# Merging two arrays of expert sums at the fifth tile from the end in place of after the twelfth tile

### Which function is being tuned?

```python
topv, topi = jax.lax.top_k(logits, TOP_K)          # TOP_K = 4, 16 experts
w = jax.nn.softmax(topv, axis=-1)
hidden = jax.nn.gelu(jnp.einsum('bld,efd->blef', x, w1) + b1, approximate=False)
exp_out = jnp.einsum('blef,edf->bled', hidden, w2) + b2
sel = jnp.take_along_axis(exp_out, topi[..., None], axis=2)
fused = jnp.sum(w[..., None] * sel, axis=2)
...
h = h + _L0_ffn_ref(_layernorm(h, axis=-1), ...)
```

### What does the change do?

The number of tiles is also stored less five (LAST), as a second element of used_i. On GpSimd the tiles up to that number (0 to 19 here) alternate between out and odd_sum; each of them waits for the landing of the tile two before it. Then both arrays' adds are waited for, the DMA that adds odd_sum to out is issued, and the last five tiles (20 to 24) add into out in one chain behind it, on one semaphore. The buffer of each of these five is picked by up to six conditions on a register, and retired is not counted any more in that part, as nothing waits for it there. VectorE has one more instruction of one element.

```diff
+LAST = 5
...
-        used_i = sb("used_i", [1, 1], i32)
+        used_i = sb("used_i", [1, 2], i32)
...
-            def add_rows(i, k):
-                to = who_id[:, k:k + 1] if isinstance(i, int) and i < FIRST else xg[:, k, AT_TOK:ROW_W].bitcast(u32)
-                odd = isinstance(i, int) and i % 2 == 1
+            def add_rows(k, to, sums, landed):
                 pool.indirect_dma_start(
-                    out=(odd_sum if odd else out)[:, :], out_offset=bass.IndirectOffsetOnAxis(ap=to, axis=0),
-                    in_=ysb[:, k, :], in_offset=None, compute_op=ALU.add).then_inc(added[1 if odd else 0], 16)
+                    out=sums[:, :], out_offset=bass.IndirectOffsetOnAxis(ap=to, axis=0),
+                    in_=ysb[:, k, :], in_offset=None, compute_op=ALU.add).then_inc(landed, 16)
...
-                add_rows(i, i % RING)
-            for j in range(2):
-                pool.wait_ge(added[j], 16 * (SPLIT // 2))
-                pool.sem_inc(retired, 1)
-            pool.dma_start(out[0:TOK, :], odd_sum[0:TOK, :], accum_op=ALU.add, max_dma_last_dim=4608).then_inc(merged, 16)
-            pool.wait_ge(merged, 16)
+                add_rows(i % RING, who_id[:, i:i + 1] if i < FIRST else token(i % RING), (out, odd_sum)[i % 2], added[i % 2])
             pool.wait_ge(tables_ready, 1)
-            used = pool.value_load(used_i[0:1, 0:1], min_val=SURE_TILES, max_val=TILES)
+            early = pool.value_load(used_i[0:1, 1:2], min_val=SURE_TILES - LAST, max_val=TILES - LAST)
+            odd = pool.snap(early // 2)
+            even = pool.snap((early + 1) // 2)
             with pool.Fori(SPLIT // RING, (TILES + SLACK) // RING) as r:
                 for pair in range(0, RING, 2):
-                    with pool.If(r * RING + pair < used):
+                    with pool.If(r * RING + pair < early):
                         for k in range(pair, pair + 2):
-
-                            with pool.If(r * RING + k < used):
-                                pool.wait_ge(y_ready, r * RING + k + 1)
-                            with pool.If(r * RING + k < used):
-                                add_rows(r * RING + k, k)
-                                pool.wait_ge(added[0], 16 * (r * RING + k + 1 - SPLIT // 2))
+                            i = r * RING + k
+                            with pool.If(i < early):
+                                pool.wait_ge(added[k % 2], 16 * (r * (RING // 2) + k // 2))
                                 pool.sem_inc(retired, 1)
+                                pool.wait_ge(y_ready, i + 1)
+                            with pool.If(i < early):
+                                add_rows(k, token(k), (out, odd_sum)[k % 2], added[k % 2])
+            pool.wait_ge(added[0], even * 16)
+            pool.wait_ge(added[1], odd * 16)
+            pool.sem_inc(retired, 2)
+            pool.dma_start(out[0:TOK, :], odd_sum[0:TOK, :], accum_op=ALU.add, max_dma_last_dim=4608).then_inc(last_added, 16)
+            for j in range(LAST):
+                i = pool.snap(early + j)
+                place = pool.snap(i - i // RING * RING)
+                pool.wait_ge(last_added, 16 * (j + 1))
+                pool.wait_ge(y_ready, i + 1)
+                for k in range(RING):
+                    with pool.If(place == k):
+                        add_rows(k, token(k), out, last_added)
+            pool.wait_ge(last_added, 16 * (LAST + 1))
...
-            V.tensor_scalar(used_i[:, :], oend[0:1, E - 1:E], float(E), None, ALU.add).then_inc(tables_ready, 1)
+            V.tensor_scalar(used_i[:, 0:1], oend[0:1, E - 1:E], float(E), None, ALU.add)
+            V.tensor_scalar(used_i[:, 1:2], oend[0:1, E - 1:E], float(E - LAST), None, ALU.add).then_inc(tables_ready, 1)
```

More of the change, by code:

```diff
@@ L331, in build @@
         added = [sem(f"added{j}") for j in range(2)]
-        retired, odd_blank, merged = sem("retired"), sem("odd_blank"), sem("merged")
+        retired, odd_blank, last_added = sem("retired"), sem("odd_blank"), sem("last_added")
         block = ctx.enter_context(nc.Block())
@@ L567, in _, with token @@
             pool.wait_ge(out_blank, 16)
-            def add_rows(i, k):
-                to = who_id[:, k:k + 1] if isinstance(i, int) and i < FIRST else xg[:, k, AT_TOK:ROW_W].bitcast(u32)
-                odd = isinstance(i, int) and i % 2 == 1
+            def add_rows(k, to, sums, landed):
                 pool.indirect_dma_start(
-                    out=(odd_sum if odd else out)[:, :], out_offset=bass.IndirectOffsetOnAxis(ap=to, axis=0),
-                    in_=ysb[:, k, :], in_offset=None, compute_op=ALU.add).then_inc(added[1 if odd else 0], 16)
+                    out=sums[:, :], out_offset=bass.IndirectOffsetOnAxis(ap=to, axis=0),
+                    in_=ysb[:, k, :], in_offset=None, compute_op=ALU.add).then_inc(landed, 16)
+            def token(k):
+                return xg[:, k, AT_TOK:ROW_W].bitcast(u32)
             pool.wait_ge(odd_blank, 16 * (ROW_TILES + 1))
```

### What did one profiled run look like?

The page is one execution under the profiler, slowest core; times in us unless marked ns, Lnnn a source line. Parts: engine busy times, 40 slices in busy tenths (PEclk is TensorE's granted clock), DMA queues, the critical chain, the costliest instruction groups (busy, mean ns, idle before and its releaser), DMA issues.

```text
span 298.2 us, 6264 instructions
## 1 busy us (share of the span) xinstructions
PE 273.3 (92%) x2060; PEld 247.6 (83%) x2060; DVE 119.2 (40%) x379; ACT 92.4 (31%) x282; POOL 105.9 (36%) x118
## 2 busy tenths in 40 slices
PE   8998879999777999999999999999999999999920
PEld 8886768777656899999999999999999999999910
DVE  4899784668866654112222222222222222222200
ACT  3005424554411313333333333333333333333300
POOL 4278924924175577322222222210222222223230
PEclk9999999999975599999999999999999999999985
DMA  6975999999999676899999999999769999872120
GB/s 237 397 236 185 292 301 280 284 341 387 388 402 400 216 224 245 229 333 375 375 376 371 375 374 374 375 372 323 272 157 358 276 315 337 262 237 28 25 23 13
DMA packets 50868, 84.74 MB, mean 284 GB/s; under 512 B 3200, under 2 KB 22464, under 8 KB 50720
## 3 DMA queue, kind: packets, MB, share of 16 engines
q1 hardware_dynamic: 45120, 76.64, 75.0%
q0 software_dynamic: 4784, 6.71, 11.4%
q10 hardware_dynamic: 944, 1.13, 1.1%
HBM read 65.73 MB, written 19.33 MB: 285 GB/s over the span
## 4 chain that ended last, share of the span: by engine, by line
PE 34%; DMA 32%; issue 17%; DVE 7%; POOL 3%; POOLq 1%; ACT 1%; SPq 1%; DVEq 0%; ACTq 0%
DMA out<-space 23%; PE ps L1460 8%; PE ps L1473 7%; DMA space<-in_x_tok 3%; DMA out<-odd_sum 3%; DMA odd_sum<-space 3%; PE ps L1234 2%; PE ps L1244 2%; PE ps L1280 2%; PE ps L1305 2%; PE ps L1406 2%; PE ps L1328 2%; PE ps L1293 2%; POOL out L572 2%; DVE stats L784 1%
## 5 line engine op out<-in xcount | busy, mean ns | idle before, releaser
L1460 PEld LDWEIGHTS ps<-space,wslots 128*128 128x128 f32 x544 | 65.6, 198 | 0.9
L1460 PE MATMUL ps<-space,wslots 128*128 128x128 f32 x544 | 65.9, 281 | 0.0
L744 ACT ACTIVATE space<-ps,wslots 128x128 f32<-128x128 f32 x136 | 38.9, 369 | 85.7 <-PE ps L1460 85.7
L1473 PE MATMUL ps<-wslots,space 128*128 128x256 f32 x272 | 61.5, 379 | 0.0
L572 POOL DMA_INDIRECT out<-space x17 | 26.4, 1554 | 91.2 <-issue 68.5
L1473 PEld LDWEIGHTS ps<-wslots,space 128*128 128x128 f32 x272 | 50.4, 190 | 6.1
L1091 DVE COPY space<-ps 128x256 f32<-128x256 f32 x24 | 10.2, 425 | 72.1 <-PE ps L1449 72.1
L744 ACT ACTIVATE space<-ps,kspace 128x128 f32<-128x128 f32 x64 | 18.3, 368 | 39.7 <-PE ps L1460 39.7
L1460 PEld LDWEIGHTS ps<-space,kspace 128*128 128x128 f32 x256 | 29.8, 192 | 0.4
L1460 PE MATMUL ps<-space,kspace 128*128 128x128 f32 x256 | 29.9, 275 | 0.0
L1473 PE MATMUL ps<-kspace,space 128*128 128x256 f32 x128 | 29.0, 379 | 0.0
(11 more groups left out here) (174 smaller groups left out, 316.6 us busy)
## 6 DMA issues: line engine op xcount, KB each, us to landing
wslots<-in_w1exp SPq DMA_DIRECT2D x17, 1028.0 KB, 11.1
wslots<-in_w2exp SPq DMA_DIRECT2D x17, 1024.0 KB, 13.2
x_sorted<-blank SPq DMA_DIRECT2D x1, 10600.0 KB, 41.0
kspace<-in_w1exp SPq DMA_DIRECT2D x8, 1028.0 KB, 10.6
kspace<-in_w2exp SPq DMA_DIRECT2D x8, 1024.0 KB, 13.4
space<-x_sorted SPq DMA_DIRECT2D x21, 132.5 KB, 10.6
vspace<-in_b SPq DMA_DIRECT2D x1, 2048.0 KB, 11.9
space<-in_x_dim SPq DMA_DIRECT2D x5, 384.0 KB, 8.7
```

The source lines that it names most:

```text
L744: o = A.activation(hid[:, k % 2, fc, :], ps[:, 2 * (k % 2) + half, f * P:(f + 1) * P], ACT.Gelu, bias=wslot(k)[:, b1_at(fc):b1_at(fc) + 1])
L1460: o = mm(ps[:, 2 * (k % 2) + half, f * P:(f + 1) * P], wslot(k)[:, w1_at(c, fc):w1_at(c, fc) + P], xgT[:, k % 2, c, :], start=(c == 0), st ...
L1473: o = mm(ps[:, 5 + k % 2, 0:D], hid[:, k % 2, fc, :], wslot(k)[:, W1_COLS + fc * D:W1_COLS + (fc + 1) * D], start=(fc == 0), stop=(fc == F ...
```

### How fast was the old version?

| what | before |
|---|---|
| time, median of 3 runs (lowest to highest) | 300.29 us (299.82 to 300.5) |
| the profiled execution: time / span | 300.23 / 298.2 us |
| PE busy | 273.3 us, 92% |
| POOL busy | 105.9 us, 36% |
| L572 adds into out | x17 recorded, 1554 ns each on POOL |
| L586 merge, issue to landing | 8.3 us, 576 KB |

### What happened to the run time?

New time over old: 0.985, so faster.

The change takes 1.5% off: 296.13 us (295.74 to 297.97, 4 runs) against 300.19 us (299.82 to 300.5, 4 runs), a ratio of 0.985 with a 95% interval of 0.981 to 0.9891. The gain is 4.1 us by the medians, or 3.3 to 5.7 us by that interval.

What follows compares the result with a forecast made beforehand. TensorE was taken as the bound: last sum at 285.5 us plus some 0.9 us of branch and issue puts the last add at 286.4 instead of 288.2, with 10 us behind it unchanged. Gain about 1.7 us: 298.6 us, between 298.0 and 300.4.

Steps and rivals of the forecast that it cites:

- TensorE sets the pace and is not moved by the change: Whole span: TensorE busy without a gap at granted clock 1.00, last sum written at 285.5 us, not moved by the change.
- The chain of adds is still behind at the last tile, and the change lets it catch up: End of GpSimd's adds: last add, 2.7 us behind its sum at 288.2 us, moves to about 286.4; gain about 1.7 us.
- the prediction's 285.0 and 286.4 us: Last tile: its sum's instruction starts at 285.01 us, and its add was forecast to start at about 286.4 us.
- The merge takes 8.3 us at most, and less behind the weight loads: Merge after tile 19's add: starts near 256.7 us, lands at 265 or earlier; tile 20's add then starts near 266.
- The conditions that pick the buffer cost a few tenths a tile, and the last tile finds its own at once: Last five adds on GpSimd: buffer conditions cost a few tenths for each tile; the last tile finds its buffer at the first.
- Everything from the last add's start to the span's end, 10 us, stays: End of the span: the 10 us from the last add's start to the span's end were held to be unchanged.

### Why was the prediction right in its direction and too small?

Two causes of about the same size, both at the very end, make 3.5 us of the measured 4.1 us. The last add now starts 1.4 us behind the start of the instruction that writes its sum and not 3.2 us (1.7 us gained), because the merge no longer stops the chain of adds in the middle of the weight loads. And the span ends 4.5 us behind the last landing and not 6.2 us (1.7 us gained), because GpSimd no longer passes a loop's remaining conditions behind that landing. The prediction had the first part and held the second to be fixed.

- *TensorE sets the pace and is not moved by the change.* Right. After the change it is busy without a gap at a granted clock of 1.00 from 200 to 286 us, and the sums come every 7.24 us in both kernels.
- *The chain of adds is still behind at the last tile, and the change lets it catch up.* Right, also in its size: 1.43 us between the sum's instruction and the add in each of four profiles with the late merge, where the prediction's 285.0 and 286.4 us make 1.4. Before, it was 3.16 and 3.04 us in two profiles. With the merge left out of the kernel before, and nothing else changed, the distance is 1.43 us too, and the last sum to the end took 11.4 us in place of 13.2. So it is the merge's stop of 10 us in the middle of the weight loads that the old chain was still paying for. A single chain beside the loads loses another 0.2 us a tile in the kernel before and 0.5 us in the one without the merge (7.4 and 7.7 against 7.24), and wins some 2 us a tile once they are over.
- *The merge takes 8.3 us at most, and less behind the weight loads.* Right: 5.6 us, with the DMA engines busy 0.51 of the stretch. Tile 20's add started at 265.8 us, where about 266 was forecast, in an execution whose sums were 1.45 us later; set against the sums it was 1.6 us early.
- *The conditions that pick the buffer cost a few tenths a tile, and the last tile finds its own at once.* About right, a little low: tiles 20 to 23 follow one another in 5.4 to 5.6 us, where before it was 4.8 to 5.1 us, 0.5 us a tile on the mean, and the last add is released by its sum. There is little room: tile 23's add lands at about 282.25 + 3.7 = 286.0 us and the last sum is there at 286.9 us. That the forecast distance came out to a tenth is in part luck. With tile 20's add 1.6 us later, as forecast, tile 23's would have landed some 0.6 us behind the last sum (an estimate from these numbers); the quick merge made up for the dearer conditions.
- *Everything from the last add's start to the span's end, 10 us, stays.* This step failed. It fell from 10.0 to 8.2 us. The 10 us were taken as one fixed piece. In the traces the add's flight took 3.6 to 3.8 us, and the last 4.2 to 4.3 us, from GpSimd's closing DRAIN to the end of the span, were the same in all eight profiles. Between the two GpSimd had to leave its loop: before, the wait for the landing stood inside the loop, so a count, seven conditions and two jumps of rounds for tiles that do not exist followed it, 1.9 us together. The new code has its last wait behind all conditions, which are then passed during the flight, and under 0.2 us follow it. Moving this wait in the kernel before brought landing to end from 6.2 to 4.6 us and the time to 0.9942 (0.9892 to 0.9992) of before. In the profile of that kernel the last add was 4.8 us behind its sum, which used up what the end had saved; about 0.5 us of this comes from a register load that the edit put behind the merge. Putting two rounds of such a loop behind the last wait of the new kernel brought the end from 4.4 to 5.6 us with short bodies and to 5.7 us with full ones. The profiles have four conditions and two jumps there, 1.3 us; the three conditions more that before passed are the 0.6 us that are left.

The Trainium skill, page "Advanced Engine Details and Errata", section "Control Flow Timing", has a compare-and-branch at about 108 ns; an estimate by it for seven is 0.8 us. Here five conditions on pairs of tiles, with one jump of the loop among them, started within 1.1 us (292.5 to 293.6 us of the profile before), 0.2 us from one to the next, so the measurement decides.

The page "Perfetto Trace Analysis" of the Trainium skill, section "DMA Instruction — SWDGE (GPSIMD)", says that the profiler's end of such an instruction is the end of the writing of descriptors, not of the movement. This case agrees: 1.55 us for the instruction, 3.8 us to landing. What stands between the last busy instruction and the end of a span is the rest of the flight, then what the sequencer still does. No timeline shows that part, but its instructions are in the profile under their source lines.

Added up from the last sum's instruction to the end of the span, before took 13.2 and 13.1 us in two profiles, and after 9.6 us in both of its own. The 3.5 us between them are inside the measured 3.3 to 5.7 us, and near its lower end. A further 0.2 us lies outside the span: the time of an execution was 2.05 us above its span on the mean of 36 executions of before, and 1.85 us above it in eight of after. It is as short with the wait moved (1.84 us) and with the merge left out (1.85 us), and why is open. The rest of the measured 4.1 us is not shown. It may lie in how long the adds take beside the weight loads, as the old chain ended 3.0, 3.2 and, with the wait moved, 4.8 us behind its sum, where the new one ended at 1.43 us each time. Executions of before, or of before with the last wait moved, that took 303 us and over were not profiled.

### What carries over to other kernels?

Split the time behind the last shown instruction into its flight and what the issuing engine still does behind the landing, and ask the profile for the source lines of its conditions; a loop with a register's bound whose wait stands inside it makes the engine leave the loop after the landing, and a wait behind the loop hides that. A serial chain that is late at the end is paying an old debt: look where it stood still, and put the stop (here a merge) where the transfers are quick, with as few links behind it as still catch up (the five here left about 1 us to spare; no other number was tried). Before comparing two profiles by their spans, find an event that the change does not touch and count from it.

### What was not expected of the hardware?

- The same ordered adds followed one another in 4.8 to 5.3 us once the weight loads were over, in the kernel before, and in 7.7 us on the mean beside them, at a DMA share of 1.01, in the kernel without the merge. The merge of 576 KB took 8.3 to 8.4 us beside them in three profiles and 5.6 us behind them in four.
- Conditions on a register that are not met cost GpSimd about 0.2 us each. From the passing of the last wait to the end of the conditions it was 1.9 us for seven, two jumps and a count, and 1.3 us for four and two jumps, with a short body to jump over as with a long one.
- The early part of the program, which the change leaves alone but for one VectorE instruction of one element, put the sum of tile 4 between 138.5 and 142.0 us in eight profiles. That is as much as the change gains at the end. It goes with the granted clock between 70 and 110 us: 0.83 where the sum was at 138.5 us, 0.79 for 139.2 to 140.3 us, 0.70 for 141.4 to 141.9 us, and 0.66 at 142.0 us.
